# Self attention, the next norm and the routing logits as one pipeline over token tiles

## The chip, the cores and the metric

The kernel runs on one core of one Trainium2 chip. The metric is device time in microseconds (us) of one execution; lower is better. The engines are TensorE (PE, with its weight loads PEld), VectorE (DVE), ScalarE (ACT), GpSimd (POOL) and SyncE (SP), which issues the DMAs.

## The reference

One layer of a perceiver on x of 16 batches x 64 tokens x 256 features, all in fp32. The middle line and the norms around it are what the change touches.

```python
x = x + cross_attention(ctx_1024, layernorm(x), mask, ...)    # 16 heads of 16, 1601 keys per batch
x = x + self_attention(layernorm(x), W_attn, W_proj)          # 16 heads of 16, 64 keys per batch, causal, alibi bias
x = x + switch_head(layernorm(x), q_w, k_w, v_w, o_w, sel_v_w, sel_o_w, route_scale)   # 8 heads, 8 experts, top 2

# self attention
q, k, v = split(x @ W_attn.T)
scores = q @ k.T / sqrt(16) + where(causal, slope[h] * (kpos - qpos), -inf)
y = softmax(scores) @ v;  return concat_heads(y) @ W_proj.T

# switch_head: routing first
logits = x @ sel_w.T;  probs = sigmoid(logits);  top 2 of 8 experts per head, normalised
```

## The kernel before

The 1024 tokens are 8 tiles of 128 (NT = 8), two batches to a tile; 256 features are two blocks of 128 (KT = 2). A tile is called n below. The program is a row of blocks, each of which starts on every engine only when all engines have left the one before:

1. Cross attention (lines up to 758), some 830 us.
2. The load block (around L1664): SP issues 12 DMAs, first for self attention (`wattn`, `alibi`, `head_rows`, `wproj`), then for the switch heads (`sel`, `rank`, `route`, `qkw`, two heads of experts).
3. `norm_finish` (L761 to L778): mean and variance of all 8 tiles, Sqrt on ScalarE, reciprocal on VectorE.
4. The projection block: normalised rows `a_xn` (L825), 16 transposes (L856), copies to `a_xs` (L841, L829), 16 matmuls of 512 columns for queries and keys of all tiles (L864), 64 for the values (L874), with their copies out (L832, L835, L844, L847).
5. The tile loop, 10 steps, software-pipelined over three tiles. In step n GpSimd spreads the keys of a tile so that each head stands in rows of its own (`a_kbd`, L924: four products with the head mask); TensorE forms the scores of tile n (L1012, 4 matmuls of 512 columns), the outputs of tile n-2 (L1024), transposes the weights of tile n-1 (L1033) and projects tile n-2 (L1040). VectorE scales the scores and adds the bias (L952), takes the maximum (L955) and subtracts it (L957), sums the exponentials (L945), takes reciprocals (L947), adds the residual (L961) and the statistics (L963). ScalarE copies (L973, L982, L988, L992) and does the Exp (L997). GpSimd scales the weights (L933).
6. `norm_finish` again.
7. The first block of the switch heads: rows of all tiles (L1172), 16 transposes (L1310), copies and their high parts (L1252, L1254), low parts (L1159), routing logits (L1316) with their exponentials (L1258), and then, behind a wait for all low parts, queries and keys of head 0 (L1330), its scores, and so on through 8 heads.
8. The expert block to the end.

Each engine works through its instructions in the order in which they are written; waits on semaphores tie them together. The order is written by hand: one step function per engine.

Of the kernel before, what the change touches and what calls it, by code (L numbers as in the profile page):

```python
# [48 lines left out]
def constants():  # L49
# [11 lines left out]
    alibi = np.where((dist <= 0)[:, None, :], alibi, np.float32(-1e30)).reshape(TQ, H * TQ)  # L61
# [699 lines left out]
def norm_finish(nc, stats, mv, rstd, sem, tag):  # L761

    step = sem(f"{tag}_norm_step")
    root = sem(f"{tag}_norm_root")
    with nc.Block() as block:
        @block.vector
        def _(v):
            for n in range(NT):
                v.bn_aggr(mv[:, n, :], stats[:, n, :]).then_inc(step, 1)
            v.wait_ge(step, NT)  # L770
            v.tensor_scalar(rstd[:, :], mv[:, :, 1], EPS, None, ALU.add).then_inc(step, 1)
            v.wait_ge(root, 1)
            v.reciprocal(rstd[:, :], rstd[:, :]).then_inc(step, 1)

        @block.scalar
        def _(act):
            act.wait_ge(step, NT + 1)
            act.activation(rstd[:, :], rstd[:, :], ACT.Sqrt).then_inc(root, 1)  # L778


# [5 lines left out]
def self_attention(nc, d, s, sb, ps, sem):  # L786
# [27 lines left out]
    v_act, v_dve = sem("a_v_act"), sem("a_v_dve")


    with nc.Block() as block:
        @block.gpsimd
        def _(pool):
            pool.memset(VB[:, :, :, :, :], 0.0).then_inc(zeroed, 1)  # L820

        @block.vector
        def _(v):
            for n in range(NT):
                v.tensor_scalar(xn[:, n, :], x1[:, n, :], mv[:, n, 0:1], rstd[:, n:n + 1], ALU.subtract, ALU.mult)\  # L825
                 .then_inc(xn_ready, 1)
            for i in (1, 3):
                v.wait_ge(x_turned, i + 1)
                v.tensor_copy(xs[:, i // 2, 512:1024], psP[:, i, :]).then_inc(xs_dve, 1)  # L829
            for i in range(4):  # L830
# [898 lines left out]
```

## Time and profile before

| what | us |
|---|---|
| device time, median of 3 runs | 1436.17 (1434.52 to 1439.23) |
| device time of the profiled execution | 1437.27 |
| its span | 1435.5 |
| TensorE busy | 1326.0 (92% of the span) |
| VectorE busy | 951.1 (66%) |
| ScalarE busy | 824.3 (57%) |
| GpSimd busy | 649.5 (45%) |

The profile cuts the span into 40 slices of 35.9 us; each digit is the busy share of one slice in tenths, PEclk the clock that was granted to TensorE, in tenths of full speed:

```profile
PE   6889999999999999999999955668899999999997
PEclk9989999999999999999999987969989999999999
```

The dip in the middle, slices 24 to 27, is the stretch that the change rewrites. The device time is 1.8 us over the span in this execution.

### The profile page before, as it was taken

Reading aid. Unit: us, or ns where it says so; the run is one execution under the profiler, and the core shown is the slowest. Engines: PE = TensorE matmul, PEld = TensorE weight load, DVE = VectorE, ACT = ScalarE, POOL = GpSimd, SP = SyncE. Lnnn points to the kernel's source line nnn. Section 1 sums busy time; section 2 is a strip of 40 time slices with the busy share of each in tenths; the row PEclk is TensorE's granted clock in tenths of the full one; section 3 lists DMA queues with packets and bytes.
Section 4 is the critical chain, followed back from the end, with each engine's and each line's share of the span. In section 5 each row is a group of like instructions: output and inputs, shape, how many; then the busy total and the mean of one; then the engine's idle time right before and its main releaser. Section 6 shows DMA issues by size and latency. Waiting matters only on the chain. (4 is left out here: it accounts for less than half of the span.)

```text
span 1435.5 us, 35221 instructions
## 1 busy us (share of the span) xinstructions
PE 1326.0 (92%) x14106; PEld 1107.5 (77%) x14106; DVE 951.1 (66%) x2474; ACT 824.3 (57%) x1509; POOL 649.5 (45%) x513
## 2 busy tenths in 40 slices
PE   6889999999999999999999955668899999999997
PEld 5578988898889888988898823357677777777775
DVE  7466677667766766676667234736967766777677
ACT  4357767767777677676776713445634444444442
POOL 2624333434253334343432005732257776777664
PEclk9989999999999999999999987969989999999999
DMA  4413223322332333223331250000011011110000
GB/s 127 119 49 86 73 73 80 92 66 73 79 84 73 73 79 86 72 75 79 79 79 42 49 224 1 2 0 1 1 59 59 20 41 59 59 49 11 1 0 30
DMA packets 70146, 86.35 MB, mean 60 GB/s; under 512 B 18289, under 2 KB 56801, under 8 KB 68705
## 3 DMA queue, kind: packets, MB, share of 16 engines
q1 hardware_dynamic: 69984, 84.12, 21.1%
q8 instruction: 112, 1.84, 0.5%
q14 instruction: 50, 0.40, 0.1%
HBM read 54.72 MB, written 3.15 MB: 40 GB/s over the span
## 5 line engine op out<-in xcount | busy, mean ns | idle before, releaser
L455 ACT ACTIVATE pT<-ps,mcols 128x512 f32<-128x512 f32 (+1 forms) x416 | 309.4, 776 | 94.0 <-PE ps L388 56.5
L511 POOL TENSOR_TENSOR cL<-ctx,cH 128x512 fp32r<-128x512 f32 (+1 forms) x64 | 123.0, 1922 | 441.1 <-ACT cH L414 359.2
L467 DVE TENSOR_TENSOR kHL<-ps,kHL 64x512 fp32r<-64x512 f32 (+2 forms) x256 | 146.6, 573 | 190.9 <-ACT kHL L427 186.3
L474 DVE CUSTOM_DVE_ANT_0 ps<-ps,mneg 128x512 f32<-128x512 f32 (+1 forms) x384 | 232.1, 650 | 33.6 <-PE ps L351 31.3
L387 PE MATMUL ps<-qh,kHL 128*128 128x256 f32 (+1 forms) x832 | 218.9, 286 | 0.1
L388 PE MATMUL ps<-q,k 128*128 128x256 f32 (+1 forms) x832 | 214.5, 281 | 0.0
L1465 ACT ACTIVATE f_part<-f_psU,f_gate 128x256 f32<-128x256 f32 x256 | 107.6, 471 | 162.2 <-PE f_psU L1583 162.2
L351 PE MATMUL ps<-kHL,qh 128*128 128x512 f32 (+2 forms) x512 | 174.9, 375 | 8.6 <-issue 5.3
L1424 POOL TENSOR_TENSOR f_acc<-f_acc,f_part 128x512 f32<-128x512 f32 x128 | 165.5, 1293 | 31.6 <-ACT f_part L1465 31.4
L1482 DVE SCALAR_TENSOR_TENSOR f_vh<-f_psV,f_gate,f_vh 128x128 f32<-128x128 f32 x448 | 155.2, 346 | 8.1 <-PE f_psV L1555 1.1
L387 PEld LDWEIGHTS ps<-qh,kHL 128*128 128x128 f32 (+1 forms) x832 | 153.7, 185 | 8.1 <-ACT pT L455 1.5
L388 PEld LDWEIGHTS ps<-q,k 128*128 128x128 f32 (+1 forms) x832 | 153.3, 184 | 7.1
L427 ACT ACTIVATE kHL<-ps 64x512 fp32r<-64x512 f32 (+2 forms) x256 | 127.6, 499 | 52.6 <-PE ps L338 48.3
L345 PE MATMUL ps<-wH,cH 128*128 128x256 f32 (+1 forms) x416 | 119.0, 286 | 0.0
L345 PE MATMUL ps<-wL,cH 128*128 128x256 f32 (+1 forms) x416 | 118.1, 284 | 0.0
L345 PE MATMUL ps<-wH,cL 128*128 128x256 f32 (+1 forms) x416 | 118.1, 284 | 0.0
L351 PEld LDWEIGHTS ps<-kHL,qh 128*128 128x128 f32 x512 | 92.1, 189 | 30.5 <-DVE mx L474 11.1
L402 PE MATMUL ps<-pT,V 128*17 128x64 f32 x6656 | 114.7, 220 | 0.1
L402 PEld LDWEIGHTS ps<-pT,V 128*17 128x17 f32 x6656 | 95.3, 97 | 21.4 <-issue 15.1
L1555 PE MATMUL f_psV<-f_vH,f_xH 128*128 128x512 f32 x256 | 107.5, 420 | 3.1 <-PEq L1146 3.1
L1555 PE MATMUL f_psV<-f_vH,f_xL 128*128 128x512 f32 x256 | 101.7, 397 | 0.0
L1555 PE MATMUL f_psV<-f_vL,f_xH 128*128 128x512 f32 x256 | 101.0, 395 | 0.0
(206 smaller groups left out, 2925.1 us busy)
## 6 DMA issues: line engine op xcount, KB each, us to landing
k<-kHL SPq DMA_DIRECT2D x192, 128.0 KB, 2.4
ctx<-in_ctxT SPq DMA_DIRECT2D x32, 512.0 KB, 4.6
vraw<-in_vw SPq DMA_DIRECT2D x8, 1024.0 KB, 5.1
oraw<-in_ow SPq DMA_DIRECT2D x8, 1024.0 KB, 7.2
ctx<-in_ctxT SPq DMA_DIRECT2D x16, 321.0 KB, 3.7
ctx<-in_ctxT SPq DMA_DIRECT2D x16, 256.0 KB, 4.3
m<-in_mask SPq DMA_DIRECT2D x16, 200.1 KB, 3.9
q_store<-pT SPq DMA_DIRECT2D x2, 1024.0 KB, 4.9
```

The costliest lines, as they stand in the source:

```text
L345: mm = pe.matmul(bank(n)[0:kw, z * DM:z * DM + DM], a[:, r, k, a0:a0 + kw], b[:, 1, k, :], start=(q == 0), stop=(q == len(prods) - 1))
L351: mm = pe.matmul(bank(n)[:, 0:w], qh[:, j % QR, i // 2, (i % 2) * P:(i % 2) * P + P], kHL[par][:, i // 2, k0:k0 + w], start=True, stop=True)
L387: pe.matmul(o, kHL[b % 2][:, h, a:a + kw], qh[:, b % QR, h, :], start=True, stop=False, skip_group_check=True)
L388: mm = pe.matmul(o, k2[:, at, h, col:col + kw], q2[:, b % 2, h, :], start=False, stop=True, skip_group_check=True)
L402: mm = pe.matmul(psO[r:r + DK + 1, x * TQ:x * TQ + TQ], V[b % 2][0:kw, t, h, :], pT[0:kw, g % PTR, h * TQ:h * TQ + TQ], start=(t == 0 and ...
L427: act.activation(kHL[par][rows, 2 * i + g, k0:k0 + w], bank(n)[rows, 0:w], ACT.Copy).then_inc(k_hi, 1)
L455: act.activation(pT[0:kw, g % PTR, c], psS[0:kw, u % 3, :], ACT.Exp, bias=s["mcols"][0:kw, 1, t, b:b + 1], scale=s["mcols"][0:kw, 0, t, b: ...
L467: v.tensor_tensor(kHL[par][other, 2 * i + g, k0:k0 + w], bank(n)[rows, 0:w], kHL[par][rows, 2 * i + g, k0:k0 + w].bitcast(F32), ALU.subtra ...
L474: v.tensor_tensor_reduce(bank(n)[:, 0:w], bank(n)[:, 0:w], bias, 1.0, -3e38, ALU.add, ALU.max, mx[:, par, i, c:c + 1]).then_inc(maxed, 1)
L1424: pool.tensor_tensor(acc[:, t, :, :], acc[:, t, :, :], part[:, x, :, :], ALU.add).then_inc(acc_step, 1)
L1482: v.scalar_tensor_tensor(out=vh[:, r, :], in0=src, scalar=gate_of(h, t, 0, e), in1=vh[:, r, :], op0=ALU.mult, op1=ALU.add).then_inc(v_step, 1)
L1555: mm = pe.matmul(psV[:, 2 * r + x, :], a[:, k, t * P:t * P + P], b[par][:, k, 512 * x:512 * x + 512], start=(q == 0), stop=(q == 5))
```

## The change

Blocks 2 to 7 above become one block. The self attention's loads, its norm and projections, the tile loop, the next norm, the transposes, the low parts and the routing logits are written as one pipeline of 14 steps, and the code of the heads' first block follows on each engine without a block boundary. In step s TensorE runs, in this order (`uses_in`): X, the transposes of tile s; the scores of tile s-1; O, the outputs of tile s-3; QK, the projection of queries and keys of tile s; Y, the output projection of tile s-3; V, the values of tile s-2; X2, the transposes of the next norm's rows for tile s-4; L, the routing logits of tile s-5; T0 and T1, the transposed weights of tile s-2. These uses share four PSUM banks in turn, so that a use waits until the one four places before it has been read. Scores have four banks of their own.

The scores are formed otherwise: 4 fp32r matmuls put the bias into PSUM (a high part and a low part, added by a stacked identity of 128 rows), and 16 fp32 matmuls on row tiles of 32 partitions and 64 columns add the products. Keys are spread over only two heads per tile of 32 rows, by two ScalarE copies with a 0/1 column as their scale, in place of GpSimd's four products. VectorE reads scores from PSUM for the maximum and the subtraction; the scale is in the query copy.

The norms' `1/sqrt` is now exp(-0.5 ln v) on ScalarE with a Newton step of four small VectorE instructions (`norm_of`); for the second norm it is done tile by tile. Rows are normalised on GpSimd. The two first heads' weight splits (`early_weights`) are done in steps 4 and 5. The buffers of self attention lie in the heads' `f_pT`, which is empty until then.

```diff
-    alibi = np.where((dist <= 0)[:, None, :], alibi, np.float32(-1e30)).reshape(TQ, H * TQ)
+    alibi = np.where((dist <= 0)[:, None, :], alibi, np.float32(-1e30))
+    alibi = alibi[:, [8 * m + 2 * strip + i for strip in range(4) for m in range(2) for i in range(2)], :].reshape(TQ, H * TQ)
...
-def norm_finish(nc, stats, mv, rstd, sem, tag):
...
-def self_attention(nc, d, s, sb, ps, sem):
...
+def self_attention(d, s, sb, sem):
...
+    kbd = part_of(2 * 512).rearrange("p (r m b h k) -> p r m b h k", r=2, m=KT, b=2, h=2)
...
+    def uses_in(step):
+        kinds = [("X", step), ("O", step - 3), ("QK", step), ("Y", step - 3), ("V", step - 2), ("X2", step - 4), ("L", step - 5),
+                 ("T0", step - 2), ("T1", step - 2)]
+        return [(kind, n) for kind, n in kinds if has(n)]
+    order = [use for step in range(STEPS) for use in uses_in(step)]
+    place = {use: i for i, use in enumerate(order)}
+    def bank(use):
+        return s["late_ps"][:, 4 + place[use] % 4, :]
...
+    def norm_of(v, n, mv, ve, rstd, newt, steps, base, log):
+        v.wait_ge(log, n)
+        v.scalar_tensor_tensor(out=newt, in0=ve, scalar=1.0, in1=rstd, op0=ALU.mult, op1=ALU.mult).then_inc(steps, 1)
+        v.wait_ge(steps, base + 1)
+        v.tensor_tensor(newt, newt, rstd, ALU.mult).then_inc(steps, 1)
+        v.wait_ge(steps, base + 2)
+        v.tensor_scalar(newt, newt, -0.5, 1.5, ALU.mult, ALU.add).then_inc(steps, 1)
+        v.wait_ge(steps, base + 3)
+        v.tensor_tensor(rstd, rstd, newt, ALU.mult).then_inc(steps, 1)
...
+    def sp_program(sp):
+        sp.dma_start(w[:, :, :], d["aWT"].rearrange("(k p) f -> p k f", p=P)).then_inc(w_in, 16)
+        sp.dma_start(parity[:, :], d["c_parity"]).then_inc(small_in, 16)
+        sp.dma_start(ident2[:, :], d["c_ident2"]).then_inc(small_in, 16)
+        sp.dma_start(alibi, d["c_alibi"]).then_inc(alibi_in, 16)
...
+        pool.memset(VB[:, :, :, :, :], 0.0).then_inc(zeroed, 1)
+        norm_rows(0)
...
+        for step in range(STEPS):
+            if has(step - 2):
+                weights_scaled(step - 2)
+            if has(step + 1):
+                norm_rows(step + 1)
+            if has(step - 4):
+                next_low(step - 4)
+            if has(step - 3):
+                next_rows(step - 3)
+            beside(step)
...
+        act.wait_ge(n1, NT + 1)
+        act.activation(rstd1[:, :], ve1[:, :], ACT.Ln).then_inc(n1_log, 1)
+        act.wait_ge(n1_log, 1)
+        act.activation(rstd1[:, :], rstd1[:, :], ACT.Exp, scale=-0.5).then_inc(n1_log, 1)
+        act.wait_ge(alibi_in, 16)
+        act.activation(alibiR[:, :], alibi, ACT.Copy).then_inc(alibi_hi, 1)
+        act.wait_ge(zeroed, 1)
+        for step in range(STEPS):
+            if has(step - 3):
+                n = step - 3
+                for i in range(2):
+                    if i == 0 and n >= 2:
+                        act.wait_ge(uses_full, place[("O", n - 2)] + 1)
+                    copy((f"T{i}", n), pT[:, n % 2, 4 * i:4 * i + 4, :].rearrange("p g q -> p (g q)"), bank((f"T{i}", n)), t_out)
...
+                full(act, ("QK", n))
+                act.activation(qs[:, n % 2, :, :].rearrange("p m q -> p (m q)"), bank(("QK", n))[:, 0:DM], ACT.Copy, scale=DK ** -0.5)\
+                   .then_inc(qk_out, 1)
+                for h in range(2):
+                    act.activation(kbd[:, n % 2, :, :, h, :].rearrange("p m b k -> p (m b) k"),
+                                   bank(("QK", n))[:, DM:2 * DM].rearrange("p (a k) -> p a k", k=TQ), ACT.Copy,
+                                   scale=parity[:, h:h + 1]).then_inc(qk_out, 1)
...
+                act.wait_ge(e_step, 2 * n + 2)
+                e = E[:, n % 2, :, :].rearrange("p h k -> p (h k)")
+                act.activation(e, e, ACT.Exp).then_inc(p_ready, 1)
...
+                copy(("X2", n), xs2[:, n % 2, :, :].rearrange("p k q -> p (k q)"), bank(("X2", n))[:, 0:DM], xs2_ready)
+                act.wait_ge(xs2_ready, n + 1)
+                act.activation(xH[:, :, n * P:n * P + P], xs2[:, n % 2, :, :], ACT.Copy).then_inc(xh_ready, 1)
+            if has(step - 5):
+                n = step - 5
+                full(act, ("L", n))
+                act.activation(lex[:, :, n, :], bank(("L", n))[:, 0:P].rearrange("p (h e) -> p h e", h=FH), ACT.Exp, scale=-1.0)\
+                   .then_inc(l_exp, 1)
+            if has(step - 3):
+                n = step - 3
+                act.wait_ge(n2, 7 * n + 3)
+                act.activation(rstd2[:, n:n + 1], ve2[:, n:n + 1], ACT.Ln).then_inc(n2_log, 1)
+                act.wait_ge(n2_log, 2 * n + 1)
+                act.activation(rstd2[:, n:n + 1], rstd2[:, n:n + 1], ACT.Exp, scale=-0.5).then_inc(n2_log, 1)
+            beside(step)
...
+        def softmax(n):
+            scores = psA.rearrange("p s (h k) -> p s h k", k=TQ)
+            v.wait_ge(s_full, n + 1)
+            v.tensor_reduce(mx.rearrange("p (s h) -> p s h", s=4), scores, AX.X, ALU.max).then_inc(e_step, 1)
+            v.wait_ge(e_step, 2 * n + 1)
+            if n >= 2:
+                v.wait_ge(uses_full, place[("T1", n - 2)] + 1)
+            v.tensor_tensor(E[:, n % 2, :, :].rearrange("p (s h) k -> p s h k", s=4), scores,
+                            mx.rearrange("p (s h) -> p s h", s=4).unsqueeze(3).to_broadcast([P, 4, 4, TQ]), ALU.subtract).then_inc(e_step, 1)
...
+        def output(n):
+            full(v, ("Y", n))
+            v.tensor_tensor(x2[:, n, :], bank(("Y", n))[:, 0:DM], x1[:, n, :], ALU.add).then_inc(y_out, 1)
+            v.wait_ge(y_out, n + 1)
+            v.bn_stats(s["stats2"][:, n, :], x2[:, n, :]).then_inc(n2, 1)
+            v.wait_ge(n2, 7 * n + 1)
+            v.bn_aggr(mv2[:, n, :], s["stats2"][:, n, :]).then_inc(n2, 1)
+            v.wait_ge(n2, 7 * n + 2)
+            v.tensor_scalar(ve2[:, n:n + 1], mv2[:, n, 1:2], EPS, None, ALU.add).then_inc(n2, 1)
...
+        v.wait_ge(alibi_hi, 1)
+        v.tensor_tensor(alibiR[64:128, :], alibi[64:128, :], alibiR[64:128, :].bitcast(F32), ALU.subtract).then_inc(alibi_lo, 1)
+        for step in range(STEPS):
+            if has(step - 1):
+                softmax(step - 1)
+            if has(step - 3):
+                output(step - 3)
+            if has(step - 1):
+                sums(step - 1)
+            if has(step - 3):
+                n = step - 3
+                norm_of(v, 2 * n + 2, mv2, ve2[:, n:n + 1], rstd2[:, n:n + 1], newt[:, n:n + 1], n2, 7 * n + 3, n2_log)
...
+        def scores(n):
+            r = n % 2
+            if n == 0:
+                pe.wait_ge(ident2_ready, 1)
+                pe.wait_ge(alibi_lo, 1)
+            if n:
+                pe.wait_ge(e_step, 2 * n)
+            pe.wait_ge(qk_out, 3 * n + 3)
+            for strip in range(4):
+                pe.matmul(psA[:, strip, :], ident2R[:, :], alibiR[:, strip * DM:strip * DM + DM], start=True, stop=False,
+                          skip_group_check=True)
+            for m in range(KT):
+                for strip in range(4):
+                    rows = slice(32 * strip, 32 * strip + 32)
                     for b in range(2):
-                            mm = pe.matmul(psA[tok_rows(b), m * 512:m * 512 + 512], qs[:, r, m, b * TQ:b * TQ + TQ],
-                                           kbd[r][:, b, m, :], start=True, stop=True, skip_group_check=True)
-
-
+                        mm = pe.matmul(psA[tok_rows(b), strip, m * P:m * P + P], qs[rows, r, m, b * TQ:b * TQ + TQ],
+                                       kbd[rows, r, m, b, :, :].rearrange("p h k -> p (h k)"), start=False, stop=True,
+                                       skip_group_check=True)
+            mm.then_inc(s_full, 1)
+        for step in range(STEPS):
+            begun = False
+            for kind, n in uses_in(step):
+                if kind != "X" and not begun and has(step - 1):
+                    scores(step - 1)
+                begun = begun or kind != "X"
+                use(kind, n)
```

On ScalarE, a step of the tile loop before (tiles n+1, n-2, n-1, n; names are output<-input, and x2 counts instructions):

```order
L973 ACTIVATE a_qs<-a_qT 128x256
L982 ACTIVATE a_VB<-a_Vc 64x16x16 x2
L988 ACTIVATE a_oT<-a_ps 128x256
L992 ACTIVATE a_pT<-a_ps 128x512 x2
L997 ACTIVATE a_E<-a_E 128x1024
```

The same engine in a full step of the changed pipeline (`late_ps` is PSUM; `f_pT` holds the buffers of self attention; `a_ve`, `a_rstd` are one column each):

```order
L909 ACTIVATE f_pT<-late_ps 128x512 x2
L909 ACTIVATE a_xs<-late_ps 128x256
L909 ACTIVATE f_pT<-late_ps 128x256
L941 ACTIVATE a_qs<-late_ps 128x256
L944 ACTIVATE f_pT<-late_ps,a_parity 128x4x64 x2
L951 ACTIVATE f_pT<-f_pT 128x1024
L956 ACTIVATE f_pT<-late_ps 64x16x16 x2
L909 ACTIVATE a_xs<-late_ps 128x256
L965 ACTIVATE f_xH<-a_xs 128x2x128
L969 ACTIVATE f_lex<-late_ps 128x8x16
L974 ACT_TABLE_LOAD
L974 ACTIVATE a_rstd<-a_ve 128x1
L976 ACT_TABLE_LOAD
L976 ACTIVATE a_rstd<-a_rstd 128x1
```

Seven instructions a tile have become thirteen and two table loads: the projections' copies, the key spreading, the next norm's copies and the logits' exponentials have come in, and each tile's Ln and Exp load a table apiece.

On TensorE, a step of the tile loop before (names are output<-moving,stationary):

```order
L1012 MATMUL a_ps<-a_kbd,a_qs 64x512 x4
L1024 MATMUL a_ps<-a_pT,a_VB 32x64 x16
L1033 MATMUL a_ps<-ident,a_E 128x128 x8
L1040 MATMUL a_ps<-wproj,a_oT 128x256 x2
```

And a full step now, in the order X, scores, O, QK, Y, V, X2, L, T:

```order
L1035 MATMUL late_ps<-ident,a_xn 128x128 x2
L1093 MATMUL late_ps<-a_alibiR,a_ident2R 128x256 x4
L1099 MATMUL late_ps<-f_pT,a_qs 64x128 x16
L1063 MATMUL late_ps<-f_pT 32x64 x16
L1042 MATMUL late_ps<-a_xs,a_w 128x128 x8
L1070 MATMUL late_ps<-f_pT 128x256 x2
L1048 MATMUL late_ps<-a_w,a_xs 64x128 x8
L1074 MATMUL late_ps<-ident,a_xn 128x128 x2
L1080 MATMUL late_ps<-sel,a_xs 128x128 x2
L1055 MATMUL late_ps<-ident,f_pT 128x128 x8
```

The projections, the transposes ahead and behind and the logits have moved into the step, and QK stands behind O, which waits for ScalarE's two copies at the head of its step.

## Rows read from the trace of the kernel before

**Rows 1.** Busy time, granted clock and DMA by stretch; the last row TensorE alone

```profile
core 0: us, PE busy (x) PEld busy (x) DVE busy (x) ACT busy (x) POOL busy (x), PEclk, DMA share, GB/s
831.10:869.20 38.10, 25.60 (x176) 16.07 (x176) 10.18 (x28) 6.63 (x13) 0.96 (x2) 0.82 0.55 211
869.20:951.70 82.50, 48.77 (x416) 26.52 (x416) 48.94 (x56) 30.46 (x57) 50.11 (x40) 0.78 0.00 1
951.70:967.50 15.80, 10.06 (x47) 8.71 (x48) 5.26 (x19) 8.88 (x16) 8.05 (x7) 0.54 0.01 1
...
847.00:861.00 14.00, 13.74 (x32) 6.00 (x32) 2.19 (x4) 2.39 (x4) 0.00 (x0) 1.00 0.50 209
943.00:949.00 6.00, 4.94 (x45) 3.87 (x46) 0.85 (x2) 1.58 (x3) 0.51 (x1) 0.50 0.00 0
...
967.50:973.00 5.50, 5.50 (x27) 1.00 0.00 0
```

**Rows 2.** Timeline at borders: start, duration, engine, line, out<-in, [idle before <-releaser]

```profile
831.35 0.38 SPq L1668 DMA_DIRECT2D wattn<-in_aWT  x1
838.77 1.28 ACT L778 ACT_TABLE_LOAD   x1 [14.77 <-PEq L1664]
847.26 13.97 PE L864 MATMUL a_ps<-a_xs,wattn 128*128 128x512 f32 x32 [0.87 <-DVE a_xs L829]
...
967.53 0.48 PE L1330 MATMUL f_psV<-f_xH,f_qkH 128*128 128x512 f32 x1
```

**Rows 3.** Groups by line, 831 to 869: busy, mean ns | idle before, releaser

```profile
L874 PE MATMUL a_ps<-wattn,a_xs 128*64 128x128 f32 x128 | 7.3, 274 | 0.0
```

**Rows 4.** Timeline of TensorE in the tile loop

```profile
899.25 0.65 PE L1024 MATMUL a_ps<-a_pT,a_VB 128*32 128x64 f32 x32
919.09 1.09 PE L1033 MATMUL a_ps<-ident,a_E 128*128 128x128 f32 x8 [2.52 <-POOL a_E L933]
920.02 1.03 PE L1040 MATMUL a_ps<-wproj,a_oT 128*128 128x256 f32 x4
943.56 1.97 PE L1033 MATMUL a_ps<-ident,a_E 128*128 128x128 f32 x8 [3.78 <-POOL a_E L933]
```

**Rows 5.** Timeline of ScalarE: the instruction forms of a step

```profile
895.88 0.38 ACT L988 ACTIVATE a_oT<-a_ps 128x256 f32<-128x256 f32 x1
896.16 1.08 ACT L992 ACTIVATE a_pT<-a_ps 128x512 f32<-128x512 f32 x2
916.64 0.85 ACT L982 ACTIVATE a_VB<-a_Vc 64x256 f32<-64x256 f32 x2 [0.82 <-PE a_ps L1024]
921.15 1.06 ACT L997 ACTIVATE a_E<-a_E 128x1024 f32<-128x1024 f32 x1 [0.28 <-DVE a_E L957]
967.81 0.79 ACT L1258 ACTIVATE f_lex<-f_psC 128x128 f32<-128x128 f32 x4 [1.36 <-PE f_psC L1316]
1203.01 0.84 ACT L1465 ACTIVATE f_part<-f_psU,f_gate 128x256 f32<-128x256 f32 x2 [1.82 <-PE f_psU L1583]
```

**Rows 6.** Timeline of ScalarE around two table loads

```profile
840.07 0.21 ACT L778 ACTIVATE a_rstd<-a_rstd 128x8 f32<-128x8 f32 x1
...
869.81 0.83 ACT L982 ACTIVATE a_VB<-a_Vc 64x256 f32<-64x256 f32 x2
870.67 1.28 ACT L997 ACT_TABLE_LOAD   x1
```

**Rows 7.** Timeline of VectorE, and groups by line of VectorE and GpSimd

```profile
839.49 0.17 DVE L771 TENSOR_SCALAR a_rstd<-a_mv 128x8 f32<-128x8 f32 x1
918.17 1.22 DVE L955 TENSOR_REDUCE a_mx<-a_E 128x16 f32<-128x1024 f32 x1
...
L961 DVE TENSOR_TENSOR x<-a_ps,x 128x256 f32<-128x256 f32 x8 | 3.4, 420 | 10.5 <-PE a_ps L1040 10.5
L933 POOL TENSOR_TENSOR a_E<-a_E,a_rs 128x1024 f32<-128x1024 f32 x8 | 15.2, 1899 | 24.2 <-DVE a_rs L947 24.2
L535 POOL TENSOR_TENSOR qb<-qs,head_rows 128x256 f32<-128x256 f32 x60 | 35.0, 614 | 0.0
```

**Rows 8.** DMA issues: out<-in, count, KB each, median us from issue to landing

```profile
alibi<-in_c_alibi SPq DMA_DIRECT2D x1, 512.0 KB, 5.2
```

More of the change, by code:

```diff
@@ L758, in _ @@
                     pe_use(pe, use)
-def norm_finish(nc, stats, mv, rstd, sem, tag):
[L763 to L778, printed above, removed]
@@ L892, in self_attention @@
-    s_full = sem("a_s_full")
-    e_step = sem("a_e_step")
-    p_ready = sem("a_p")
-    r_step = sem("a_r_step")
-    n_ready = sem("a_n")
-    t_full = sem("a_t_full")
-    t_out = sem("a_t_out")
-    o_full = sem("a_o_full")
-    o_out = sem("a_o_out")
-    y_full = sem("a_y_full")
-    y_out = sem("a_y_out")
-    def run(eng, step):
-        for n in range(NT + 2):
-            step(n, n % 2)
-    def has(n, back):
-        return not isinstance(n, int) or 0 <= n - back < NT
-    def row(a, n):
-        return a[:, bass.ds(n, 1), :].rearrange("p a f -> p (a f)")
@@ L1146, in switch_head, with _ @@
         with nc.Block() as block:
+            @block.sync
+            def _(sp):
+                att_sp(sp)
             @block.gpsimd
@@ L1155, in weights, with early_weights @@
                                        wH[par][:, :, :].bitcast(F32), ALU.subtract).then_inc(qkw_lo, 1)
-                for i in range(4):
-                    k, c = i // 2, slice(512 * (i % 2), 512 * (i % 2) + 512)
-                    pool.wait_ge(xh_ready, i + 1)
-                    pool.tensor_tensor(xL[:, k, c], xs[:, k, c], xH[:, k, c].bitcast(F32), ALU.subtract).then_inc(xl_ready, 1)
-                weights(0, 0)
-                weights(1, 1)
+                def early_weights(step):
+                    if step in (4, 5):
+                        weights(step - 4, step - 4)
+                att_pool(pool, early_weights)
                 for q in range(4):
@@ L1170, in _ @@
             def _(v):
[L1171 to L1174 removed]
+                att_dve(v)
+                v.wait_ge(s["gate_in"], 32)
                 v.wait_ge(l_exp, NT)
@@ L1240, in _ @@
             def _(act):
-                act.wait_ge(s["ffn_loads"], s["ffn_loads_total"])
                 def weights(h, par):
@@ L1247, in weights, with early_weights @@
                        .then_inc(qkw_hi, 1)
[L1248 to L1259 removed]
+                def early_weights(step):
+                    if step == 4:
+                        act.wait_ge(s["qkw_in"], 16)
+                    if step in (4, 5):
+                        weights(step - 4, step - 4)
+                att_act(act, early_weights)
                 act.wait_ge(zeroed, 2)
@@ L1278, in heads @@
                         act.activation(qkT[:, i // 2, 512 * (i % 2):512 * (i % 2) + 512], psV[:, i, :], ACT.Copy).then_inc(qk_out, 1)
-                        if i == 0 and more:
+                        if i == 0 and more and h:
                             weights(h + 1, 1 - par)
@@ L1599, in _, with build @@
             heads(pe, head)
-def build(nc, d, out, stages=3):
+def build(nc, d, out):
     with ExitStack() as whole:
@@ L1663, in build @@
-            s["attn_loads_total"], s["ffn_loads_total"] = 16 * len(first), 16 * len(late)
-            with nc.Block() as block:
-                @block.sync
-                def _(sp):
-                    for dst, src in first:
-                        sp.dma_start(dst, src).then_inc(s["attn_loads"], 16)
-                    for dst, src in late:
-                        sp.dma_start(dst, src).then_inc(s["ffn_loads"], 16)
-                    for h in range(2):
-                        load_experts(sp, d, s, h, h)
```

474 lines of the change are left out of this document (195 added, 279 removed).

## The prediction

> **What bounds the kernel now.** I read the slices first: TensorE is busy 9 tenths nearly everywhere, and one dip stands in the middle. The windows then price the dip by stage [rows 1]: from 831.1 us, the end of cross attention, to 869.2 lie loads, norm and projections; to 951.7 the tile loop; to 967.5 the second norm, transposes and logits. In all 136.4 us, in which TensorE is busy 25.6 + 48.8 + 10.1 = 84.4, at mean clocks of 0.82, 0.78 and 0.54. The timeline shows where the rest goes [rows 2]: SP starts the loads at 831.35, and only when it has issued all twelve does the next block begin (838.8); the first projection comes at 847.3; after the loop the norm begins at 952, and the first product of the heads at 967.5. No engine is full in the loop: it takes 10.3 us a tile for 6.1 each of TensorE, VectorE and GpSimd (82.5/8, and the busy columns over 8) [rows 1]. So this stretch is bound by a chain over engines and by stage borders, and a pipeline can shorten it. The 468 us behind 967.5 stay as they are. What the change is worth is the new time from 831.1 to the heads' first product, against 136.4.
>
> **TensorE in a full step.** Queries and keys are 8 matmuls of 128 columns where 16 of 512 took 13.97: 13.97/8 = 1.75 [rows 2], at clock 1.00, the 2.4 GHz level [rows 1]. Values: 7.3/8 = 0.91 [rows 3]. O 0.65, T 1.09, Y 1.03; X and X2 are 4 transposes of the kind of T, 0.55 [rows 4]; logits a quarter of QK, 0.44. The new scores have no row. Their 16 matmuls of 128 columns and 64 outputs cost at most what those of V do one after another, 16 x 7.3/64 = 1.83 [rows 3], and with four row tiles at once a quarter, 0.46; the four bias matmuls have 256 columns of fp32r, and 24 such of 512 are what fills the first 5.5 us of the heads [rows 1], so 4 x 5.5/24/2 = 0.46. Scores are 0.9 to 2.3; I take 2.3, the serial row. Sum 8.7 a tile at 2.4 GHz and 17.4 at 1.2, where T takes 1.97 instead of 1.09 [rows 4].
>
> The row tiles are one place for a rule. No row here has matmuls on 32 partitions; V, on all 128, gives 0.114 each [rows 3]. The Trainium skill (TensorE: Matmul & The Clock Gate, Packing small matmuls) states that four row tiles of K=32 ran 3.07 times as fast as one after another. By it the scores would take 1.0 instead of 2.3; since they stand on the path only in the fill, the sum below would be some 2.5 us less.
>
> **ScalarE in a full step, which I take to be the bound.** In its order: two copies of T, 1.08. Then it waits, except for the copies of X and O that lie inside: T1's copy releases O (0.65), QK follows on TensorE (1.75), and two handoffs cost some 0.15, 2.55 in all. The query copy and the two key copies: the latter have a column as scale, like the pair of 0.84, and with a pipelined query copy 1.15. Exp 1.06. The two V copies 0.85. X2's copy and, dependent on it, the high part, 0.38 each, 0.8. Logits 0.79/4, say 0.25 [rows 5]. Then Ln and Exp of one column, 0.21 each, each behind a table load of 1.28: 3.0 [rows 6]. Sum 1.08 + 2.55 + 1.15 + 1.06 + 0.85 + 0.8 + 0.25 + 3.0 = 10.7 us. The table loads are 2.6 of this. A load could cost more than its row; there it starts 0.03 after the end of the copies, and the ACTIVATE at 840.07 starts 0.02 after the load of 838.77 [rows 2, 6]. I take 1.28.
>
> VectorE beside it: three passes over 1024 elements at 1.22, the residual and the statistics 0.42 each, small instructions near 0.2: 6.3 [rows 7]. After ScalarE's last Exp it does the four Newton instructions (0.9) and then the softmax of the next tile (2.45), done 3.4 into the next step, while ScalarE's Exp asks for it at 4.8: hidden. GpSimd: 1.9 for the weights, 0.61 each for two row normalisations and a low part: 3.7 [rows 7]; it lies behind the Newton step, and its rows are wanted by X2 a step later: hidden. TensorE: 8.7 of 10.7, but in the wait before O it stands idle, as it does in the loop now, where the clock averages 0.78 [rows 1]. If O and QK run at 1.2 GHz the step is 2.4 longer; I take a fifth of that, 0.5.
>
> **The sum, in times of this execution.**
> Fill. Block entry at 831.4; statistics, a load with Ln, a load with Exp, Newton (0.8 + 3.0 + 0.9) and the first rows on GpSimd bring X of tile 0 to 836. But ScalarE must first convert the bias: its DMA is the fourth, issued near 832.7, landing 5.2 later [rows 8] at 837.9, converted by 839.0. X copied 839.4; QK(0) at the low clock 3.5, 842.9; copies 844.1; scores(0), part cold, 2.7, and QK(1) 3.5 behind them, 850.3; copies 851.4; scores(1) and QK(2) 4.1, 855.5; copies, Exp and V 3.1: ScalarE begins step 3 at 858.6.
> Steps 3 to 7: 5 x (10.7 + 0.5) = 56.0; step 3 has no X2 and steps 3 and 4 no logits (-1.3), steps 4 and 5 each split a head's weights (+1.3): 914.6.
> Step 8 has no QK: 1.08 + 0.75 + 0.38 + 1.06 + 0.85 + 0.8 + 0.25 + 3.0 = 8.2, and 1.2 more because the Exp now reaches VectorE's softmax early; step 9 has no Exp, 7.1: 931.1.
> Drain: T copies 1.1, O cold 1.2, copy 0.4, Y cold 1.9, residual to variance 1.3, Ln 0.2, load and Exp 1.5, Newton 0.9, rows 0.6, X2 0.5, copy and high part 0.8, low part 0.65, handoffs some 1.8: 12.9, 944.0.
> The heads' products began at full clock after 5.9 us of logits; now they follow an idle TensorE: some 2.5 us of cold running. 946.5 against 967.5: 21 us less. The span becomes 1414.5, its execution 1.8 more, 1416.3; the profiled execution of before was 1.1 over the median, so 1415 to 1416 as a median. I give 1416. (Measuring cannot tell less than 0.3%, about 4 us, from no change.)
>
> **The rivals.**
> (1) TensorE stays mostly at 1.2 GHz in the pipeline. For it: 0.50 from 943 to 949 with 4.9 of 6 us busy [rows 1]. Against: 847 to 861 is without a gap and at 1.00, and the new step fills TensorE to 80% where the loop had 59%. Price: 2.4 - 0.5 = 1.9 in five steps and some 3 elsewhere, 13: 1429. Chance 0.16.
> (2) The fill and drain are shorter than I walk them: the bias lands sooner, the first projections run warm (2 x 1.75), the scores are tiled (2.5), the heads start warm (2.5): 9 less, 1407. For it: loads in flight ahead of the bias are 768 KB only; against, idle at 836. Chance 0.16.
> (3) Slower: a change of the function table stalls ScalarE beyond its 1.28. It happens 18 times (now 4 times in this stretch, in the four places where the function changes), every one on the engine that I hold for the bound. Decides from 21/18 = 1.2 us extra per load on. With an extra like the load itself, 1.3, it gives 23 and 1439 or more. For it: the four loads here stand where ScalarE waits anyway, so that a stall could hide; against: 0.02 to 0.03 us of gap on either side [rows 2, 6]. Chance 0.07.
> The Trainium skill (ScalarE: Activation LUTs, What ACT_TABLE_LOAD costs) puts a switch at about 1283 ns for the load plus about 1380 ns of drain; the row has the same 1.28, and no gap that would be the drain. By the page the sum would be 18 x 1.38 = 25 us more, 1441.
> (4) Slower too: TensorE cold throughout becomes the bound, 17.4 a step in place of 11.2: 31 more in five steps, 1447. It decides once a step exceeds 15.4. A cold engine would then be busy without a gap, which is where the rows show the full clock. Chance 0.03.
> (5) The pipeline does not overlap as written, because shared banks or a queue's order tie the steps (GpSimd's next rows stand behind the Newton step and ahead of the weights). Two us a step over ten steps: 1436. Chance 0.04.
>
> **How the numbers follow.** The forecast, 1408 to 1424, has 0.54. With (1) and (2) the time is faster with 0.86, and part of (5) adds 0.01: 0.87. Within 0.3% lies most of (5) and part of (3), 0.05; slower 0.08. The range of 8 in 10 leaves out (3) to (5) and a little of either side: 1402 to 1432.
>
> **What would show it.** In the new profile a ScalarE step of 10.5 to 11.5 us between its Ln instructions, two loads of 1.28 in each without gaps; a wait for QK of about 1.8 in each step; the heads' first product near 946; TensorE's clock in the pipeline about 0.85; scores at 0.9 to 2.3. A step of 13 says that (1) or (3) holds, and the clock or the gap beside the loads tells which. I am wrong if VectorE or GpSimd turns out to be what ScalarE waits for, or if the heads' part behind the border changes by more than 3 us.

## The result, and the profile after

The changed kernel takes 1430.28 us in the median of eight runs (1425.32 to 1431.92) beside 1437.33 of the kernel before (1434.52 to 1442.58): a ratio of 0.9941, 95% interval 0.9928 to 0.9953, so faster by 0.6%, some 8.5 us. Forecast were 1416 us and 21 us of gain. The sign and the range held, the size did not: more than half of the expected gain is missing.

The profiled execution of after took 1431.2 us (span 1429.4). Its page has busy times and slices that answer to those shown of before:

```profile
span 1429.4 us, 35940 instructions
PE 1329.5 (93%) x14426; PEld 1129.9 (79%) x14426; DVE 934.2 (65%) x2482; ACT 848.6 (59%) x1562; POOL 634.6 (44%) x502
PE   6889999999999999999999957758899999999997
...
PEclk9989999999999999999999968779999999999998
```

The dip of TensorE is still there, in slices 24 to 28. The windows of after price it by stage (columns as in [rows 1]): the fill, then steps 3 to 7 of the pipeline one by one, then its last steps and the drain.

```profile
832.90:860.00 27.10, 16.40 (x164) 13.89 (x172) 10.71 (x21) 10.98 (x22) 9.74 (x9) 0.67 0.79 299
860.00:869.60 9.60, 7.49 (x146) 6.26 (x146) 5.80 (x11) 7.32 (x15) 3.11 (x2) 1.00 0.01 2
869.60:882.10 12.50, 8.72 (x116) 7.73 (x116) 5.94 (x15) 8.60 (x18) 5.01 (x4) 0.84 0.01 1
882.10:895.50 13.40, 9.95 (x120) 8.81 (x120) 5.58 (x13) 8.89 (x20) 6.25 (x5) 0.75 0.01 2
895.50:908.50 13.00, 10.07 (x120) 8.92 (x120) 5.23 (x10) 8.37 (x19) 6.25 (x5) 0.75 0.01 2
908.50:921.80 13.30, 10.17 (x118) 8.84 (x118) 5.58 (x12) 8.36 (x18) 3.82 (x3) 0.74 0.01 1
929.00:960.00 31.00, 15.94 (x135) 12.84 (x134) 4.75 (x22) 17.13 (x35) 8.42 (x8) 0.67 0.00 1
```

Steps 5 to 7 take 13.0 to 13.4 us where 11.2 to 11.8 were expected, and in them the granted clock is 0.75; step 4 stands between, with 12.5 us at 0.84. No engine is full: ScalarE, taken for the bound, is busy 8.4 to 8.9 us of the 13. The timeline of TensorE shows one step and the start of the next:

```profile
878.12 0.72 PE L1093 MATMUL late_ps<-a_alibiR,a_ident2R 128*128 128x256 f32 x4
878.76 0.69 PE L1099 MATMUL late_ps<-f_pT,a_qs 32*64 32x128 f32 x32
883.24 1.08 PE L1063 MATMUL late_ps<-f_pT 128*32 128x64 f32 x32 [3.79 <-issue]
884.25 3.78 PE L1042 MATMUL late_ps<-a_xs,a_w 128*128 128x128 f32 x16
887.83 1.28 PE L1070 MATMUL late_ps<-f_pT 128*128 128x256 f32 x4
889.04 1.15 PE L1048 MATMUL late_ps<-a_w,a_xs 128*64 128x128 f32 x16
```

The scores (L1093, the four bias products, and L1099, the row tiles) end at 879.45. Then TensorE has nothing for 3.8 us. O (L1063) and the projections of queries and keys (L1042) behind that gap run at 1.2 GHz: 1.08 and 3.78, where they take 0.65 and 2.05 at 2.4 GHz, as e1's rows below show. Y (L1070) still pays a little, 1.28 instead of 1.03. By L1048 the clock is back. ScalarE has the same step:

```profile
888.13 0.38 ACT L941 ACTIVATE a_qs<-late_ps 128x256 f32<-128x256 f32 x1 [3.31 <-PE late_ps L1042]
...
891.77 0.26 ACT L969 ACTIVATE f_lex<-late_ps 128x128 f32<-128x128 f32 x1
892.04 1.28 ACT L974 ACT_TABLE_LOAD   x1
893.34 0.20 ACT L974 ACTIVATE a_rstd<-a_ve 128x1 f32<-128x1 f32 x1
893.56 1.28 ACT L976 ACT_TABLE_LOAD   x1
894.85 0.20 ACT L976 ACTIVATE a_rstd<-a_rstd 128x1 f32<-128x1 f32 x1
...
895.48 1.06 ACT L909 ACTIVATE f_pT<-late_ps 128x512 f32<-128x512 f32 x2
```

So the two engines wait for each other in turn. ScalarE reloads its function table twice and TensorE is idle; that idle time cools TensorE, and ScalarE then waits 3.31 us for the cold projection. The wait for QK was to be about 1.8.

Where the 14.9 us between the profiled 1431.2 and the sum's 1416.3 lie:

| part | summed | after | more |
|---|---|---|---|
| start of the stretch | 831.1 | 832.9 | 1.8 |
| fill, to the T copies of step 3 | 27.5 | 27.0 | -0.5 |
| steps 3 to 7 (859.86 to 921.82) | 56.0 | 62.0 | 6.0 |
| steps 8 and 9 (to 944.81) | 16.5 | 23.0 | 6.5 |
| drain, to the heads' first product at 958.76 | 12.9 | 13.9 | 1.0 |
| cold start of the heads and the rest | 470.5 | 470.6 | 0.1 |

The steps are counted from one pair of T copies on ScalarE (the row at 895.48) to the next. Against before, the stretch from the end of cross attention to the heads' first product fell from 136.5 to 125.9 us; of these 10.6, 1.8 went in the later start and 2.7 behind the border (470.6 against 468.0), which leaves the span's 6.1.

### The profile page after: what moved, and what is told of

It reads as the page before. It is cut to its first block and busy times, and to the rows that moved or that the text cites. A ratio compares the mean times of both kernels' runs of the same rounds, so it can differ in the third digit from the quotient of the medians.

```text
span 1429.4 us, 35940 instructions
## 1 busy us (share of the span) xinstructions
PE 1329.5 (93%) x14426; PEld 1129.9 (79%) x14426; DVE 934.2 (65%) x2482; ACT 848.6 (59%) x1562; POOL 634.6 (44%) x502
## 5 line engine op out<-in xcount | busy, mean ns | idle before, releaser
L1498 ACT ACTIVATE f_part<-late_ps,f_gate 128x256 f32<-128x256 f32 x256 | 107.3, 471 | 164.4 <-PE late_ps L1616 164.4
L1515 DVE SCALAR_TENSOR_TENSOR f_vh<-late_ps,f_gate,f_vh 128x128 f32<-128x128 f32 x448 | 155.2, 346 | 7.6 <-PE late_ps L1588 0.2
L1526 DVE SCALAR_TENSOR_TENSOR x<-late_ps,f_gate,x 128x256 f32<-128x256 f32 x256 | 122.3, 478 | 43.7 <-PE late_ps L1616 43.6
L1588 PE MATMUL late_ps<-f_vH,f_xH 128*128 128x512 f32 x256 | 107.0, 418 | 3.1 <-PEq L1201 3.1
L1616 PE MATMUL late_ps<-f_oH,f_cH 128*128 128x512 f32 x256 | 108.0, 422 | 1.1 <-POOL f_cL L1466 1.1
```

The lines of the kernel that those rows point to most:

```text
L1515: v.scalar_tensor_tensor(out=vh[:, r, :], in0=src, scalar=gate_of(h, t, 0, e), in1=vh[:, r, :], op0=ALU.mult, op1=ALU.add).then_inc(v_step, 1)
```

## The experiments

The theory after this reading: (A) TensorE falls to 1.2 GHz because the short scores leave it idle while ScalarE finishes its step, and this costs about 2.4 us a step; (B) the two table loads cost their 2.6 us a step on ScalarE and nothing more. The main rival: the steps are tied by buffers or by a queue's order, so that a warm TensorE or a lighter ScalarE would gain little. All ratios are to the kernel before, run on the same chip in the same batch (medians of before: 1438.24 for e1 to e4, 1439.99 for e5 to e8, 1437.00 for e9 and e10).

### e1: TensorE kept busy

```
             if i >= 4:
                 pe.wait_ge(*bank_read(i - 4))
+            if kind == "O":
+                for _ in range(26):
+                    pe.matmul(o[:, DM:2 * DM], ident2R[:, :], alibiR[:, 0:DM], start=True, stop=True, skip_group_check=True)
```

> The changed kernel with 26 fp32r matmuls of 256 columns (0.115 us each warm, 3.0 us in all) added on TensorE ahead of every O, into the unused half of O's own PSUM bank; nothing else differs. They fill the 3.3 to 3.8 us in which TensorE waits for ScalarE's copies of T. Theory (the missed 2 us a step are the clock: O 1.08 and QK 3.78 at 1.2 GHz where 0.65 and 2.05 were counted): the steps of tiles 4 to 7 fall from 13.3 to 11.0 us, the clock in them goes from 0.75 to 1.00, steps 8 and 9 win 2 each on O, Y and V; in all 12 to 14 us less than the changed kernel, some 1417. Rival A (the step is ScalarE's own work and handoffs, the clock only follows): no change or slower, 1430 to 1435. Rival B (more load on TensorE delays O): 1 to 2 us a step slower.

Measured: 1418.61 us, ratio 0.9859 (0.9834 to 0.9884). TensorE does 26 products more in every step and the kernel is 0.8% faster than after. Its timeline and windows:

```profile
892.40 3.37 PE L1034 MATMUL late_ps<-a_alibiR,a_ident2R 128*128 128x256 f32 x26
895.94 0.65 PE L1066 MATMUL late_ps<-f_pT 128*32 128x64 f32 x32 [0.17 <-ACT f_pT L909]
896.52 2.05 PE L1045 MATMUL late_ps<-a_xs,a_w 128*128 128x128 f32 x16
898.41 1.03 PE L1073 MATMUL late_ps<-f_pT 128*128 128x256 f32 x4
...
883.70:905.30 21.60, 20.99 (x288) 18.68 (x287) 11.01 (x23) 17.08 (x36) 12.53 (x10) 1.00 0.01 2
```

The clock is 1.00, O takes 0.65, the projection 2.05, Y 1.03, and steps 4 to 7 fall to 10.5 to 11.4 us, near the 10.7 that the sum had at full clock. Together they take 43.8 us (872.37 to 916.16 between T copies) where after has 52.3, so 2.1 less in each. Step 3, which ran at full clock in after too, pays for the added products: 12.5 us instead of 9.7. The heads' first product comes at 947.60 instead of 958.76, with the same start of the stretch. (A) holds: steps tied by buffers or by a queue's order would have stayed at 13.

### e5: the same with 8 fillers

```
-                for _ in range(26):
+                for _ in range(8):
```

> As the run with 26 filling matmuls ahead of O, but with 8 of them (0.9 us): by this TensorE is as long at work ahead of O as the prediction had counted for scores (2.3 us where 1.35 came). Question: was the clock lost because the row tiles made the scores short? If yes, O and QK run warm as with 26 and the time is near 1419. If the idle time that is left ahead of O (about 2.4 us at 13 us a step) still lets the clock fall, the time is 1426 to 1431, as the changed kernel. I expect the second in most steps, 1427.

Measured: 1420.13 us, 0.9851 (0.9827 to 0.9875), no different from e1, and against what I expected.

```profile
884.31 1.21 PE L1034 MATMUL late_ps<-a_alibiR,a_ident2R 128*128 128x256 f32 x8
887.84 0.65 PE L1066 MATMUL late_ps<-f_pT 128*32 128x64 f32 x32 [2.32 <-ACT f_pT L909]
888.42 2.05 PE L1045 MATMUL late_ps<-a_xs,a_w 128*128 128x128 f32 x16
...
875.60:897.20 21.60, 17.45 (x256) 15.14 (x256) 11.02 (x23) 17.07 (x36) 12.52 (x10) 1.00 0.01 2
897.20:909.40 12.20, 10.15 (x126) 8.83 (x126) 5.58 (x12) 8.46 (x19) 3.82 (x3) 0.86 0.01 1
```

In steps 4 to 6, 1.21 us more of work behind the scores is enough: O still waits up to 2.60 us, yet the clock stays at 1.00. It did not hold everywhere. In step 7 O waited only 1.80 us, but the projection behind it took 3.14 us, the clock was 0.86 and the step 12.2 us; in step 9 it fell again. The added work is about what the sum had over-counted the scores by (2.3 taken, 1.33 measured). So scores of the length that I had taken would have kept TensorE warm in steps 4 to 6, as far as other work in their place can show it.

### e4: V ahead of O on TensorE

```
-        kinds = [("X", step), ("O", step - 3), ("QK", step), ("Y", step - 3), ("V", step - 2), ("X2", step - 4), ("L", step - 5),
+        kinds = [("X", step), ("V", step - 2), ("O", step - 3), ("QK", step), ("Y", step - 3), ("X2", step - 4), ("L", step - 5),
```

> The changed kernel with V in place two of TensorE's step, ahead of O instead of behind Y. Theory for the drain: in steps 8 and 9 ScalarE waits 2.6 and 3.8 us for V behind O, its copy and a cold Y; with V ahead these steps fall from 11.7 and 11.3 to about 9 and 8.5: 4 to 6 less. In the full steps V (0.9 us) now lies in the wait ahead of O: 0 to 1 us a step, more if it keeps the clock up. Expected 1421 to 1426. If steps 8 and 9 are bound by table loads or VectorE, no change, 1430.

Measured: 1422.67 us, 0.9890 (0.9864 to 0.9916), as expected. The gain lies in two places: steps of 9.0 us at the end, where ScalarE had waited for V, and part of the cold running (clock 0.90 from 880 to 915).

### e2: no table loads in the steps

In `act_program` the second norm's first function is Exp, as its second is, so that no table changes. The norm's scale is then another one.

```
-                act.activation(rstd2[:, n:n + 1], ve2[:, n:n + 1], ACT.Ln).then_inc(n2_log, 1)
+                act.activation(rstd2[:, n:n + 1], ve2[:, n:n + 1], ACT.Exp).then_inc(n2_log, 1)
```

> The changed kernel with Exp in the place of the second norm's Ln, so that no table is loaded in the 8 steps (the second norm's scale is then wrong; the instruction count is the same but for the 16 loads). If a load costs its 1.28 on ScalarE and nothing else, a step falls by 2.6 to 10.7 and the whole by 8 x 2.6 = 21: 1409. If also the wait of TensorE before O (3.8 us, of which 2.6 go) is what lets its clock fall, O and QK run warm and a step falls to 8.3 to 8.5: 30 to 35 less, 1395 to 1400. If the loads were hidden by something else that bounds the step (VectorE, GpSimd), less than 10 us.

Measured: 1394.82 us, 0.9699 (0.9677 to 0.9721), 35 us under after. The window of steps 3 to 7:

```profile
859.30:898.80 39.50, 36.63 (x594) 31.62 (x592) 29.17 (x58) 28.07 (x74) 24.05 (x19) 1.00 0.01 2
```

Steps 4 to 7 take 7.9 to 8.4 us at a clock of 1.00, 5 less than steps 5 to 7 of after. 2.6 of this are the loads (two rows of 1.28 gone), the other 2.4 the cold running of O, QK and Y (0.43, 1.73 and 0.25 by the rows), since with the loads went most of TensorE's idle time before O (0.3 to 1.1 us is left of 3.8). So (B) does not hold: each load cost about twice its own row, once on ScalarE and once through TensorE's clock.

### e3: the loads moved into ScalarE's wait for QK

```
+            if has(step - 4):
+                n = step - 4
+                act.wait_ge(n2, 7 * n + 3)
+                act.activation(rstd2[:, n:n + 1], ve2[:, n:n + 1], ACT.Ln).then_inc(n2_log, 1)
+                act.wait_ge(n2_log, 2 * n + 1)
+                act.activation(rstd2[:, n:n + 1], rstd2[:, n:n + 1], ACT.Exp, scale=-0.5).then_inc(n2_log, 1)
```

These lines stand behind O's copy of the next step instead of at the end of their own; VectorE's Newton step and GpSimd's rows move to the same step.

> The changed kernel with Ln and Exp of the second norm moved on ScalarE from the end of a step to behind the copy of O in the next step, where it waits 3.3 us for QK; the Newton step on VectorE moves behind the softmax, the next rows on GpSimd into the same step. Same work. Theory (a serial ScalarE chain with a cold O and QK): the 3.0 us of loads and functions slip under O and QK, T's copies come 3 us sooner after TensorE's last work, so that its clock stays up: step 9.5 to 10.3 us, 17 to 22 us less in all, 1408 to 1413. Rival (the wait moves: VectorE waits for the Exp now in the middle of its step and delays residual and sums): step 11.5 to 13, 1420 to 1430.

Measured: 1412.81 us, 0.9833 (0.9801 to 0.9864). ScalarE's timeline has both loads where its wait for QK was, and the wait is gone:

```profile
885.17 0.38 ACT L909 ACTIVATE f_pT<-late_ps 128x256 f32<-128x256 f32 x1 [0.60 <-PE late_ps L1063]
885.58 1.28 ACT L937 ACT_TABLE_LOAD   x1
886.87 0.20 ACT L937 ACTIVATE a_rstd<-a_ve 128x1 f32<-128x1 f32 x1
887.09 1.28 ACT L939 ACT_TABLE_LOAD   x1
888.38 0.20 ACT L939 ACTIVATE a_rstd<-a_rstd 128x1 f32<-128x1 f32 x1
888.49 0.37 ACT L947 ACTIVATE a_qs<-late_ps 128x256 f32<-128x256 f32 x1
```

The time is in the expected range. Steps 4 to 7 take 9.0 to 9.5 us, and the clock is 1.00 in steps 6 and 7 (883.2 to 901.6); from 901.7 to 925.0, without QK, it is 0.71.

### e6: the norms' square root on VectorE

Ln, Exp and their loads go for both norms. VectorE computes 1/sqrt from a seed of the number's bits (shift by one, subtract from 0x5f3759df) and three Newton rounds, 12 instructions on one column.

```
-        v.wait_ge(log, n)
-        v.scalar_tensor_tensor(out=newt, in0=ve, scalar=1.0, in1=rstd, op0=ALU.mult, op1=ALU.mult).then_inc(steps, 1)
...
+        op(0, v.tensor_scalar, rstd.bitcast(I32), ve.bitcast(I32), 1, None, ALU.logical_shift_right)
+        op(1, v.tensor_scalar, rstd.bitcast(I32), rstd.bitcast(I32), -1.0, float(0x5f3759df), ALU.mult, ALU.add)
+        op(2, v.tensor_scalar, ve, ve, -0.5, None, ALU.mult)
+        for r in range(3):
+            op(3 + 3 * r, v.tensor_tensor, newt, ve, rstd, ALU.mult)
+            op(4 + 3 * r, v.tensor_tensor, newt, newt, rstd, ALU.mult)
+            op(5 + 3 * r, v.scalar_tensor_tensor, out=rstd, in0=newt, scalar=1.5, in1=rstd, op0=ALU.add, op1=ALU.mult)
```

> The changed kernel with both norms' 1/sqrt on VectorE alone: a start value from the bits of the variance (shift and subtract) and three Newton rounds, 12 small instructions in place of 4, no Ln, Exp or table load on ScalarE. It keeps the whole result. In the run without loads a step took 8.0 us; VectorE's 8 more instructions of about 0.19 us are 1.5 a step, and VectorE was then busy 14.8 of 20 us, so it may become the bound: step 8.0 to 9.5. The fill loses two loads (2.6, hidden in part by the wait for the bias) and the last tile's norm is 1.5 shorter. Expected 1393 to 1405. Rival: the VectorE chain (softmax behind the Newton rounds) makes the step over 10.5, 1410 or more.

Measured: 1395.50 us, 0.9689 (0.9668 to 0.9711), in the expected range: the whole computation, and faster than both kernels. Windows and timeline of two and of one of its steps:

```profile
882.70:898.10 15.40, 15.40 (x242) 13.10 (x241) 13.57 (x38) 10.57 (x27) 9.63 (x8) 1.00 0.01 2
...
882.11 0.10 DVE L849 TENSOR_SCALAR a_rstd<-a_ve 128x1 int32<-128x1 int32 x1
...
884.39 0.16 DVE L849 SCALAR_TENSOR_TENSOR a_rstd<-a_newt,a_rstd 128x1 f32<-128x1 f32 x1
```

In this window TensorE is busy without a gap: it is the new bound. The steps from 4 on take 7.4 to 8.5 us. The 12 instructions take 2.4 us of VectorE (882.11 to 884.55), which is busy 13.57 of 15.40 and still hides them.

### e9, e7 and e10: what else can be had

e9 is e6 with the conversion of the bias behind the copy of X(0), so that the first projection need not wait for the bias's DMA:

```
-        act.wait_ge(alibi_in, 16)
-        act.activation(alibiR[:, :], alibi, ACT.Copy).then_inc(alibi_hi, 1)
...
+                if n == 0:
+                    act.wait_ge(alibi_in, 16)
+                    act.activation(alibiR[:, :], alibi, ACT.Copy).then_inc(alibi_hi, 1)
```

e7 has this and e4's order of uses. It was the first of the three to run.

> The run before with two more edits: V ahead of O in TensorE's step (4 to 6 us alone, and it won 7.6), and ScalarE converts the bias behind the copy of tile 0's X instead of ahead of it (2 us: the bias landed 2 us after X was ready). Expected 5 to 9 us below the run without loads on ScalarE, 1386 to 1398. If VectorE bounds the step, V ahead of O gives nothing but in the drain: 3 to 4 less only.

Measured: 1408.86 us, 0.9787 (0.9766 to 0.9808), slower than e6 by 13 us where I expected it faster. The timeline of TensorE has a wait that e6 hasn't:

```profile
874.18 0.44 PE L1069 MATMUL late_ps<-ident,a_xn 128*128 128x128 f32 x2 [2.00 <-ACT f_pT L957]
883.32 0.44 PE L1069 MATMUL late_ps<-ident,a_xn 128*128 128x128 f32 x2 [2.00 <-ACT f_pT L957]
```

Four banks of `late_ps` go round in the order of the uses, and a use waits until the one four places before has been read. With V in second place, X2 takes V's bank, and V's copies (L957) stand on ScalarE behind Exp. The clock was 0.89 from 875 to 905. Whether the order or the bias was at fault, e9 tells:

> The 1/sqrt on VectorE and the later conversion of the bias, with V in its old place behind Y: of the last two edits only the second. It tells which of them cost 13 us against the run with 1/sqrt on VectorE alone (1395.5). Theory: V ahead of O did it, since O's old place in the bank rotation passes to V and X2 then waits 2.0 us in each step for ScalarE's V copies, which stand behind Exp; so this kernel is at 1393 to 1394, 2 us below. Rival: the bias conversion delays ScalarE's first copies; then 1397 to 1408.

Measured: 1392.12 us, 0.9692 (0.9669 to 0.9715). The order was at fault. Against e6 the ratio is the same within its interval, so the bias's part is not shown as a gain of the whole, though the heads' first product comes at 918.33 instead of 924.12 (2.1 of it from the start of the stretch, see below). e10 puts V first only in steps 8 and later, where no QK follows:

```
+        if step >= NT:
+            kinds = kinds[4:5] + kinds[:4] + kinds[5:]
```

> As the kernel beside it, but V ahead of O in steps 8 and 9, which have no QK. There the V copy waits behind O, its copy and a cold Y (2.6 and 3.8 us in the changed kernel). If the drain is as it was, 2 to 5 us less, 1389 to 1392; if the bank rotation makes X2 wait for the V copy there too, no change.

Measured: 1392.93 us, 0.9694 (0.9670 to 0.9717): no gain over e9.

### e8: the loads' border alone, on the kernel before

The twelve loads are issued inside the first norm's block and the projections' block instead of a block of their own; nothing is pipelined.

```
+        if loads:
+            @block.sync
+            def _(sp):
+                loads(sp)
...
+        @block.sync
+        def _(sp):
+            s["loads_late"](sp)
```

> The kernel before with one part of the change alone: SP issues the self attention's four loads beside the first norm and the other eight beside the projections, instead of all twelve in a block of their own. The timeline has 7.4 us from the block's begin to the norm's; the norm then takes 2.4 us, the loads' issue 2. Theory: 6 to 7 us faster than before, 1431, that is, nearly all that the change won (8.6 us) is this border. Rival: the first projection waits for the weights (issued 831.4, landed 836) or the bias and nothing is won beyond 3 us, 1435.

Measured: 1430.16 us, 0.9939 (0.9914 to 0.9964). That is the whole change's ratio, by one of its parts, and more than the 6 to 7 us expected. The norm's table load starts at 831.39 instead of 838.77 [rows 2], beside SP's first issue:

```profile
831.39 1.28 ACT L783 ACT_TABLE_LOAD   x1 [7.34 <-PEq L586]
831.40 0.37 SPq L1675 DMA_DIRECT2D wattn<-in_aWT  x1
...
840.35 15.51 PE L873 MATMUL a_ps<-a_xs,wattn 128*128 128x512 f32 x32 [0.88 <-DVE a_xs L838]
```

The first projection comes 6.9 us earlier than at 847.26, the heads' first product 9.6. Not all of the 9.6 is the border: the tile loop's last product ends 7.4 earlier (943.48 instead of 950.83), and most of the rest is the routing logits, which took 3.81 us here at a granted clock of 1.00 and 5.90 in before at 0.61; nothing here ties that difference to the edit. The change contains this part as well, so the rest of it, the tile pipeline, brought nothing measurable on top: what it gained at the other borders was given back in table loads and cold products.

## Why the prediction was right in direction and wrong in size

**What bounds the stretch**, a chain over engines with stage borders: right. e8 shows one border's price, and e1, e2 and e6 show that the steps follow the chain between ScalarE and TensorE.

**The scores**, 0.9 to 2.3, taken 2.3 from the serial row: inside the bounds, mis-sized. They measured 1.33 (878.12 to 879.45), with the 16 row-tiled products at 0.69 instead of 1.83. The Trainium skill (TensorE: Matmul & The Clock Gate, Packing small matmuls) has 3.07 for four row tiles with 512 columns of data; here, with 128 columns and the outputs in two halves of PSUM's partitions, it was 1.83/0.69 = 2.65, with the 1.83 an estimate of mine. I weighed only what the scores cost on the path, 2.5 us in the fill. That shorter work leaves TensorE idle longer and so cools it was not weighed.

**The clock allowance of 0.5 us a step** is the step that failed. The cold price was right (2.4 a step expected; 0.43 in O, 1.73 in QK and 0.25 in Y by the rows, and QK at full clock was 2.05, not 1.75), its share was not: a fifth was taken without a row for it. In step 4 QK paid it (3.64) and O did not (0.65), and in steps 5 to 7 it was paid in full. Steps 3 to 7 came out 6.0 us over the sum. I had argued from 80% of TensorE's time filled against 59% before; with the shorter scores and longer steps it was 10.1 of 13.2, 76%. Rival (1) had this price and came to 1429, but had been given 0.16. Its wording, mostly at 1.2 GHz, is too strong: at a mean clock of 0.75, TensorE was at either level for about half of a step.

**ScalarE's step of 10.7**: right as a sum along the chain, 2.55 us of waiting for TensorE included. With the clock held up by e1 the steps took 10.5 to 11.4. ScalarE by itself was not full: it was busy 17.1 of 21.6 us in e1 and 8.4 to 8.9 of 13 in after, where it waits 3.3 us of a step for the projection.

**Steps 8 and 9**, 16.5 us summed and 23.0 measured: two things were missing, the cold TensorE again and a wait of the chain. V stands on TensorE behind O, O's copy and Y. With QK gone, ScalarE arrives early and waits for V:

```profile
936.37 2.04 PE L1070 MATMUL late_ps<-f_pT 128*128 128x256 f32 x4 [0.64 <-ACT f_pT L909]
938.35 1.68 PE L1048 MATMUL late_ps<-a_w,a_xs 128*64 128x128 f32 x16
940.07 0.78 ACT L956 ACTIVATE f_pT<-late_ps 64x256 f32<-64x256 f32 x2 [3.84 <-PE late_ps L1048]
```

My sum put V's copies right behind ScalarE's own work. In step 8 the wait was 2.59, in step 9 3.84; e4, with V first, brought the last steps to 9.0. With TensorE warm in e1 the two steps took 18.8 us (916.16 to 934.99). So 4.2 of the 6.5 went with the cold O, Y and V, and 2.3 are the wait that stays when they are warm. With the 6.0 above, some 10 of the missing 14.9 us are TensorE's clock.

**The fill**: 27.0 against 27.5, right as a sum. The bias was converted by 841.7, 0.9 later than the walk had it after the shift of the start, and the scores were shorter.

**The table loads**, rival (3): wrong, as forecast. Each takes 1.28 us, with gaps of 0.01 to 0.03 on either side (rows from 891.77 to 893.34, and the like in all 16 places of the pipeline). The drain of 1380 ns that the Trainium skill (ScalarE: Activation LUTs, What ACT_TABLE_LOAD costs) adds to a switch is not seen here, and 1441 us did not come.

**The drain**, 1.0 more. GpSimd's row normalisation takes 1.22 us, not the 0.61 of [rows 7], whose row is of another operation; this explains 0.6; the other 0.4 is open.

```profile
954.92 1.22 POOL L884 TENSOR_SCALAR a_xn<-x,a_mv,a_rstd 128x256 f32<-128x256 f32 x1 [3.31 <-DVE a_rstd L852]
```

**The heads' start** was to cost 2.5 and cost 2.7 behind the border, but only some 0.6 of it lies in their first products and scores; where the other 2 are was not settled.

**The start of the stretch**, 1.8 us later. Cross attention's last products took 3.75 us instead of 1.97, behind the same idle time of 2.40 us in every kernel. Kernels that have the same code there show either time (1.97 in before, e2, e4, e5, e7, e8 and e9, 3.36 to 3.75 in after, e1, e3, e6 and e10), so this is not of the change. What decides it is open, and with it why TensorE was cold behind one idle time and not behind an equal one.

## What to carry to other kernels

When a pipeline leaves an engine waiting in each step, price the step with TensorE cold behind that wait and with TensorE warm, and let the two be the bounds of the range: a fraction between them needs a row that shows it, and a shorter product can make the step longer. Put a function table's switch where its engine waits anyway, or compute the function elsewhere: two loads a tile cost 2.6 us on ScalarE and 2.4 more in a cold TensorE. And run each part of a large change alone, since one small part, loads issued beside the norm, took as much off the median as the whole.

## What the runs showed of the hardware

- TensorE was granted 0.75 on average in steps of 13 us with one idle time of 2.9 to 3.8 us before O (after, steps 5 to 7), and 1.00 in steps of 11 us with 2.3 to 2.6 idle before O (e5, steps 5 and 6). One idle time alone did not decide it: e5's step 7 had 1.80 us of it and a clock of 0.86, and behind the same 2.40 us the last products of cross attention took 1.97 us in some kernels and up to 3.75 in others. Products without use made the kernel 0.8% faster than after, and 26 of them no more than 8.
- Sixteen products of 32 partitions, 64 columns of weights and 128 of data, four row tiles at once, took 0.69 us at 2.4 GHz and 1.16 at 1.2 GHz (848.32 in after's fill).
- GpSimd's subtract-and-multiply with two columns as operands took 1.22 us for 128x256, its product of two such tiles 0.61 [rows 7].
- Twelve dependent VectorE instructions on one column took 2.4 us, 0.2 each, less than two table loads (2.56).
